# Second-layer attention in two key parts with a running maximum, inputs contiguous for each load, and new orders of work

## The edit

Layer 1's attention has eight steps in place of four: each group of four heads once for keys 0 to 255 (c = 0) and once for keys 256 to 511 (c = 1). A step of part 0 does the whole of peaks, maximum, scores, exponential and values for its keys, and its sums stay in a tile "kept". A step of part 1 takes its peaks against queries that already carry the first maximum, so it finds by how much the maximum rises; "drop" is that rise, "fade" its exponential, "spread" brings it to the layout of the sums by 16 small matmuls, and "merge" multiplies the kept sums by it and adds the new ones. The host lays each load's bytes out contiguously (chunks of the MLP weights, the parts of the QKV weights), rows that go to all partitions are repeated 128 times in DRAM, and the load of layer 0's Q and K weights and that of the rope tables are each cut in two. All engine assignments and orders of pieces are new (the tables ELSEWHERE and ORDER), with 33 pieces of warm matmuls for 38: before, 14 of them stand at places 405 to 559 of the order, between layer 0's last norm and the first scores of layer 1; after the change 5 stand at places 400 to 425, and none from there to the end of layer 1's attention. In the new ORDER the eight exponentials of part 0 stand at places 507 to 578, among the last pieces of layer 0's MLP and layer 1's keys of half 1, and those of part 1 at 609 to 669.

```diff
-NWARM = 38
-STEPS = [(u, qh, g) for u in range(LAYERS) for qh in query_halves(u) for g in range(NQ)]
-TURNED = [n for n, step in enumerate(STEPS) if step == (step[0], 0, 0)]
+NWARM = 33
+STEPS = [(0, qh, g, 0) for qh in query_halves(0) for g in range(NQ)] + [(1, 0, g, c) for c in range(2) for g in range(NQ)]
+FIRST_1 = 2 * NQ
+TURNED = [STEPS.index((0, 0, 0, 0)), STEPS.index((1, 0, 0, 1))]
...
-LOADS = ("cond_b", "cond", "x0", "x1", "ada0", "col", "eye", "qk0", "x2", "x3", "trig", "unit", "v0", "row_v", "ada1", "ada2",
-         "grow", "row", "proj0", "t1", "t2")
+LOADS = ("cond_b", "x0", "x1", "ada0", "col", "eye", "k0", "trig0", "x2", "x3", "unit", "q0", "trig1", "v0", "cond", "row_v",
+         "ada1", "ada2", "grow", "row", "proj0", "t1", "t2")
...
+def last_step(u, qh):
+    return step_of(u, qh, NQ - 1, u)
+def before(n):
+    return n - NQ if STEPS[n][3] else None
...
-def key_parts(u):
-    return range(1 + u)
-def keys_of(u, c):
-    n = L // len(key_parts(u))
-    return slice(c * n, (c + 1) * n)
-def peak_pieces(n, c):
-    return [piece for m in range(4) for piece in (("pe", "peaks", n, m, c), ("dve", "reduce", n, m, c))]
+def keys_of(n):
+    u, _, _, c = STEPS[n]
+    return tokens_of(c) if u else slice(0, L)
+def tokens_of(h):
+    return slice(h * TH, (h + 1) * TH)
+def output_before(n):
+    return [i for i in range(1, n, 2) if STEPS[i][3] == STEPS[i][0]][-1]
+def score_tiles(n):
+    return range(2 if STEPS[n][0] else 4)
+def value_tiles(n):
+    return range(TT if STEPS[n][0] else T)
...
         if u and h == 0:
-            pieces += [piece for n in range(step_of(1, 0, 0), len(STEPS)) for piece in peak_pieces(n, 0)]
+            pieces += [piece for g in range(NQ) for piece in step_pieces(step_of(1, 0, g, 0))]
...
 def step_pieces(n):
-    pieces = peak_pieces(n, key_parts(STEPS[n][0])[-1])
+    u, _, _, c = STEPS[n]
+    pieces = [piece for m in range(4) for piece in (("pe", "peaks", n, m), ("dve", "reduce", n, m))]
     if n in TURNED:
-        pieces += [("dve", "top", n)] * STEPS[n][0] + [("pe", "row", n), ("dve", "put", n), ("act", "put", n)]
+        pieces += [("dve", "top", n)] * u + [("pe", "row", n), ("dve", "put", n), ("act", "put", n)]
     else:
         pieces += [("dve", "top", n), ("sp", "top_row", n)]
-    for m in range(4):
+    if c:
+        pieces += [("dve", "drop", n), ("act", "fade", n), ("pe", "spread", n)]
+    for m in score_tiles(n):
         pieces += [("pe", "scores", n, m), ("act", "exp", n, m)]
         if m % 2:
             pieces += [("pe", "values", n, m - 1), ("pe", "values", n, m)]
     pieces.append(("dve", "lanes", n))
-    if n % 2:
+    if c:
+        pieces.append(("dve", "merge", n))
+    if n % 2 and c == u:
         pieces += [("dve", "recip", n), split("scale", n), ("dve", "back", n)]
     return pieces
...
-        half_top = sb("half_top", [P, NQ, 2 * QUAD], F32R)
+        half_top = sb("half_top", [P, NQ, BLOCK], F32R)
+        drops = sb("drops", [P, 2, 2 * QUAD])
+        fades = sb("fades", [P, 2, 2 * QUAD])
+        kept = sb("kept", [P, NQ, NB, BLOCK])
...
+        def weights_at(n, m):
+            return 2 * (n % 2) + m if STEPS[n][0] else m
+        def top_slot(n):
+            u, _, g, c = STEPS[n]
+            if u and c == 0:
+                return half_top[:, g, :], None
+            earlier = [i for i in range(n) if i % 2 == n % 2 and (STEPS[i][0] == 0 or STEPS[i][3])]
+            return top[:, n % 2, :], earlier[-1] if earlier else None
...
+        def row_free(n):
+            return [done("pe", "scores", before(n), 1)] if before(n) else []
...
-                        "qk0": lambda: [w[:, 0:PROJ[0]].rearrange("p (k n) -> p k n", k=KC)[:, :, 0:2 * C]
-                                        for w in (wf, w_f32)],
...
-                    sp.dma_start(stage[c % NSTAGE][:, :], w_split[:, c * CHUNK:(c + 1) * CHUNK]
+                    sp.dma_start(stage[c % NSTAGE][:, :], w_split[c]
...
+                        if before(n):
+                            pe.wait_ge(*top_landed(before(n)))
...
-                        t = 2 * tp + s
+                        t = 2 * (c if u else tp) + s
...
+                def spread(n):
+                    rooms("spread", n)
+                    pe.wait_ge(*done("act", "fade", n))
+                    bank = place("spread", n)
+                    for b in range(P // BLOCK):
+                        for h in range(QUAD):
+                            at = (h % 2) * QUAD + h // 2 * TT
+                            last = nc.tensor.matmul(bank[BLOCK * h:BLOCK * (h + 1), b:NB:P // BLOCK],
+                                                    eye[:, BLOCK * b:BLOCK * (b + 1)], fades[:, n % 2, at:at + TT],
+                                                    start=True, stop=True)
+                    last.then_inc(signal["pe", "spread"], 1)
...
-                        last = nc.tensor.matmul(ps_o[32 * h:32 * h + HD + 1, n % 2, :], va[:, t, QUAD * g + h, :],
-                                                pr[:, 2 * tp + h // 2, h % 2, s, :], start=(t == 0), stop=(t == T - 1))
+                        last = nc.tensor.matmul(ps_o[32 * h:32 * h + HD + 1, n % 2, :], va[:, TT * c + t, QUAD * g + h, :],
+                                                pr[:, weights_at(n, 2 * tp + h // 2), h % 2, s, :],
+                                                start=(t == 0), stop=(t == value_tiles(n)[-1]))
...
+                    to, _ = top_slot(n)
+                    if c:
+                        r = to[:, 0:2 * QUAD]
+                        ins = nc.vector.scalar_tensor_tensor(r, r.bitcast(F32), 0.0, half_top[:, g, 0:2 * QUAD].bitcast(F32),
+                                                             ALU.min, ALU.add)
                         if n in TURNED:
...
+                def drop(n):
+                    _, _, g, _ = STEPS[n]
+                    ve.wait_ge(*done("dve", "top", n))
+                    if before(n) - 2 >= FIRST_1:
+                        ve.wait_ge(*done("act", "fade", n - 2))
+                    to, _ = top_slot(n)
+                    nc.vector.tensor_tensor(drops[:, n % 2, :], to[:, 0:2 * QUAD].bitcast(F32),
+                                            half_top[:, g, 0:2 * QUAD].bitcast(F32), ALU.subtract
+                                            ).then_inc(signal["dve", "drop"], 1)
+                def merge(n):
+                    _, _, g, _ = STEPS[n]
+                    ve.wait_ge(*done("dve", "lanes", n))
+                    ve.wait_ge(*done("pe", "spread", n))
+                    first = kept[:, g, :, 0:HD + 1]
+                    step(nc.vector.tensor_tensor(first, first, place("spread", n)[:, 0:NB].unsqueeze(2).to_broadcast(
+                        [P, NB, HD + 1]), ALU.mult))
+                    settled()
+                    second = lanes[:, n % 2, :, 0:HD + 1]
+                    nc.vector.tensor_tensor(second, second, first, ALU.add).then_inc(signal["dve", "merge"], 1)
...
+                    to = lanes[:, n % 2]
+                    if u and c == 0:
+                        to = kept[:, g]
+                    elif n >= 2:
+                        ve.wait_ge(*done_split("scale", output_before(n)))
+                    nc.vector.transpose(to.rearrange("p j d -> p (j d)"), ps_o[:, n % 2, :]
+                                        ).then_inc(signal["dve", "lanes"], 1)
...
+                    if n >= FIRST_1 + 2:
+                        ac.wait_ge(*done("pe", "values", n - 2, 1))
+                    elif n:
+                        ac.wait_ge(*done("pe", "values", min(n, FIRST_1) - 1, weights_at(n, m) // 2 * 2 + 1))
                     else:
                         ac.wait_ge(*done("dve", "mod_0", 1))
                         ac.wait_ge(*done("pe", "gates"))
                         ac.wait_ge(*done("pe", "net_1"))
-                    nc.scalar.activation(pr[:, m].rearrange("p e s t -> p e (s t)"), pair_of("scores", n, m)[:, :, :],
-                                         ACT.Exp, scale=SCALE).then_inc(signal["act", "exp"], 1)
+                    nc.scalar.activation(pr[:, weights_at(n, m)].rearrange("p e s t -> p e (s t)"),
+                                         pair_of("scores", n, m)[:, :, :], ACT.Exp, scale=SCALE
+                                         ).then_inc(signal["act", "exp"], 1)
+                def fade(n):
+                    ac.wait_ge(*done("dve", "drop", n))
+                    if before(n) - 2 >= FIRST_1:
+                        ac.wait_ge(*done("pe", "spread", n - 2))
+                    nc.scalar.activation(fades[:, n % 2, :], drops[:, n % 2, :], ACT.Exp, scale=SCALE
+                                         ).then_inc(signal["act", "fade"], 1)
...
     w_split = np.concatenate([t(a[L0 + "fc1_w"].T), t(a[L0 + "fc2_w"].T), t(a[L1 + "w_fo"]), t(a[L1 + "w_fc"])],
-                             axis=1)
+                             axis=1).reshape(P, NCHUNK, CHUNK).transpose(1, 0, 2)
```

(126 more changed lines are left out.)

231 lines of the change are left out of this document (94 added, 137 removed), and 51 rows, old and new, of the table ORDER.

## What the kernel has to compute

```python
# layer 0
ada = silu(cond) @ ada_w.T + ada_b
g1, g2, s1, s2, sh1, sh2 = split(ada, 6)
h = _ln(x) * (1.0 + s1) + sh1
q, k, v = h @ qkv_w.T + qkv_b            # 16 heads of 16
q = q * cos + rotate_half(q) * sin       # and k
attn = softmax(q @ k.T / sqrt(16))
x = x + (attn @ v @ proj_w.T + proj_b) * g1
h2 = _ln(x) * (1.0 + s2) + sh2
x = x + (gelu(h2 @ fc1_w.T + fc1_b) @ fc2_w.T + fc2_b) * g2
# layer 1
shift1, scale1, shift2, scale2 = split(swiglu(cond @ w_t1 + b_t1) @ w_t2 + b_t2, 4)
h = _rmsnorm(x, g1) * (1.0 + scale1) + shift1
x = x + mha(h, w_qkv, b_qkv, w_ao, b_ao, 16)     # rope on q and k, softmax
h = _rmsnorm(x, g2) * (1.0 + scale2) + shift2
x = x + swiglu(h @ w_fc + b_fc) @ w_fo + b_fo
```

## Where the time went without the edit

| quantity | value |
|---|---|
| time, median of 3 runs (lowest, highest) | 209.76 us (207.19, 215.91) |
| the profiled execution's own time | 209.56 us |
| its span on the slowest core (all cores) | 207.8 us (199.5 to 207.8) |
| PE busy | 185.1 us, 89% |
| DVE busy | 144.7 us, 70% |
| ACT busy | 91.3 us, 44% |
| POOL busy | 83.6 us, 40% |
| moved by DMA | 13.40 MB |

### Profiler output for the unedited kernel

One profiled execution on the slowest core, in us unless ns is written; L12 is line 12 of the kernel. 1 busy time (PEld: TensorE's weight loads), 2 busy tenths in 40 slices (PEclk: granted clock), 3 DMA queues, 4 the chain that ended last, 5 costly groups with the idle time before them and its releaser, 6 DMA issues.

```text
span 207.8 us, 4245 instructions; the slowest of 8 cores (199.5 to 207.8 us)
## 1 busy us (share of the span) xinstructions
PE 185.1 (89%) x1548; PEld 130.8 (63%) x1548; DVE 144.7 (70%) x287; ACT 91.3 (44%) x124; POOL 83.6 (40%) x101
## 2 busy tenths in 40 slices
PE   5378999798899999999998899998899999688996
PEld 4156877484454445557796599865656545358995
DVE  3553899959979998969277358888885556473432
ACT  3011345101577877688710256413315599232420
POOL 1215479279502095447412755531460021020541
PEclk9856999886999999999999999999965899999999
DMA  4899941220003003432101000200110031000001
GB/s 96 184 324 297 298 166 24 77 82 24 0 4 101 6 1 101 127 132 62 42 3 50 0 0 3 50 0 3 50 52 3 1 105 54 0 0 3 0 3 50
DMA packets 7012, 13.40 MB, mean 65 GB/s; under 512 B 1488, under 2 KB 2896, under 8 KB 6736
## 3 DMA queue, kind: packets, MB, share of 16 engines
q1 hardware_dynamic: 6992, 13.13, 21.4%
HBM read 12.83 MB, written 0.26 MB: 63 GB/s over the span
## 4 chain that ended last, share of the span: by engine, by line
PE 53%; issue 20%; DVE 14%; DMA 6%; POOL 4%; ACT 1%; SPq 1%; DVEq 0%; POOLq 0%
PE ring L869 10%; PE ps_b L892 7%; DVE top L1073 7%; PE ring L739 6%; PE ps_o L838 5%; PE ring L785 4%; PE ring L804 4%; PE ring L679 3%; DMA eye<-in_ident 3%; DMA stage<-in_w_split 3%; PE ring L768 2%; DVE pr L949 2%; PE ps_b L710 2%; PE ps_b L869 2%; POOL wl L1567 2%
## 5 line engine op out<-in xcount | busy, mean ns | idle before, releaser
L1361 ACT ACTIVATE pr<-ring 128x1024 f32<-128x1024 f32 x48 | 47.3, 1030 | 14.8 <-PE ring L804 13.5
L1073 DVE TENSOR_REDUCE top<-ring 128x2 fp32r<-128x1024 f32 (+1 forms) x48 | 48.3, 1035 | 6.6 <-PE ring L785 6.5
L785 PE MATMUL ring<-kt,qt 64*128 64x512 f32 (+1 forms) x128 | 25.2, 428 | 4.0 <-DVE turned L1050 1.5
L838 PE MATMUL ps_o<-pr,va 128*17 128x256 f32 x384 | 26.4, 382 | 1.1 <-ACT pr L1361 1.0
L1473 POOL TENSOR_TENSOR rstd<-mv,minus_half 128x1 f32<-128x1 f32 x14 | 8.3, 601 | 39.9 <-DVE mv L1016 25.6
L1567 POOL TENSOR_TENSOR wl<-stage,wh 128x512 fp32r<-128x512 f32 x16 | 21.0, 1325 | 7.5 <-ACT wh L1388 6.3
L804 PE MATMUL ring<-qt,kt 64*128 64x256 f32 x192 | 22.2, 323 | 2.0 <-DVE top L1073 1.1
L804 PEld LDWEIGHTS ring<-qt,kt 64*128 64x128 f32 x192 | 14.5, 190 | 15.1 <-DVE top L1073 5.3
L785 PEld LDWEIGHTS ring<-kt,qt 64*128 64x128 f32 x128 | 12.2, 205 | 13.9 <-issue 4.9
L679 PE MATMUL ring<-zeros 128*128 128x512 f32 x52 | 19.0, 497 | 2.2 <-DVE top L926 2.2
L1532 POOL CAST wh<-stage 128x512 fp32r<-128x512 f32 x15 | 9.5, 638 | 18.9 <-DMA stage<-in_w_split 18.6
(11 more groups left out here) (165 smaller groups left out, 371.3 us busy)
## 6 DMA issues: line engine op xcount, KB each, us to landing
stage<-in_w_split SPq DMA_DIRECT2D x20, 256.0 KB, 2.7
pr<-in_w_ada SPq DMA_DIRECT2D x2, 512.0 KB, 7.9
wf<-in_w_t SPq DMA_DIRECT2D x1, 1024.0 KB, 16.4
wf<-in_w_f SPq DMA_DIRECT2D x1, 1024.0 KB, 5.1
row<-in_rows SPq DMA_DIRECT2D x1, 640.0 KB, 11.2
qt<-top_t SPq DMA_DIRECT2D x40, 1.0 KB
xs<-in_x SPq DMA_DIRECT2D x4, 128.0 KB, 5.8
wf<-in_w_f SPq DMA_DIRECT2D x1, 512.0 KB, 9.1
```

The lines of the kernel that those rows point to most:

```text
L785: last = nc.tensor.matmul(found[:, e, :], qt[rows, qh, g, a, t * P:(t + 1) * P], kt[rows, g, a, keys_of(u, c)], start=True, stop=True)
L838: last = nc.tensor.matmul(ps_o[32 * h:32 * h + HD + 1, n % 2, :], va[:, t, QUAD * g + h, :], pr[:, 2 * tp + h // 2, h % 2, s, :], start=(t ...
L1073: nc.vector.tensor_reduce(to.rearrange("p (e c) -> p e c", e=2)[:, :, a * TT + t], found_of(n, m, c), AX_X, ALU.max, negate=True).then_inc ...
L1361: nc.scalar.activation(pr[:, m].rearrange("p e s t -> p e (s t)"), pair_of("scores", n, m)[:, :, :], ACT.Exp, scale=SCALE).then_inc(signal ...
```

## Forecast, written ahead of the run

The prediction took a chain through layer 1's attention, with exponentials waiting for the maximum over all keys, to set the end. It summed 209.8 - 4.5 - 1.3 - 2 = 202.0 us, range 196.5 to 208.5.

## On the chip

The edit cost 4.9% of the run time.

The changed kernel took 219.65 us (217.05 to 230.34), against 209.15 us (207.19 to 215.91) before. The ratio is 1.0487, with a 95% interval of 1.0249 to 1.0724: it is slower. In part of the runs of every kernel the cores of one die are granted a lower clock and the time is longer; the ratios leave such runs out, the medians don't. The profiled execution took 220.24 us, with a span of 218.5 us on the slowest core.

What follows compares the result with a forecast made beforehand.

Steps and rivals of the forecast that it cites:

- For the start, where smaller loads let layer 0's keys begin sooner, I take 1 us: At the kernel's start, smaller loads were to let layer 0's keys begin sooner: an estimated gain of 1 us.
- Another 1 us for the new order of layer 0: In layer 0, the new order of pieces was to gain an estimated 1 us.
- 8.2 - 2.8 - 0.9 = 4.5 us off the path: Layer 1's attention: eight exponentials moved ahead, 8.2 us, less 2.8 for drops and merges and 0.9 for the crowded part before.
- The estimate for drops and merges: Layer 1's attention, part 1: VectorE's new drops and merges cost 0.7 us a step, 2.8 us, estimated from a 0.45 us transpose.
- The crowded part ahead: Before part 1 of layer 1's attention, where part 0 adds four transposes, 1.8 us, to a busy VectorE: charged 0.9 us.
- Another 2.5 us if the stretch at half clock gets shorter, of which I take half.: Around 156 to 162 us, where TensorE runs at half clock: a possible gain of 2.5 us, counted as 1.3.
- The way to the other side: VectorE takes added work one for one, 4.6 us; clock stays at half, 3 us; layer 0's order loses: 211 us; slower 0.10.

## Looking back

### Why the prediction was wrong

The prediction was 202.0 us (196.5 to 208.5), with a chance of 0.10 for slower. The kernel took 219.65 us, 4.9% more than before. Kernels are compared below "at equal clock", by the median span of the cores whose mean granted TensorE clock was 0.955 or more; in this way the kernel before took 202.15 us and the changed one 210.4 us, 8.25 us more. The main cause is the place of one load. The conditioning vector, 1 KB, was loaded second before and fifteenth after. ScalarE's silu of it then ran at 15.09 us in place of 4.09, VectorE stood idle for 8.03 us behind it, and layer 0's first modulation came at 18.16 us in place of 13.23. With this load alone put back to second place, the changed kernel took 205.9 us at equal clock in place of 210.4, which is 4.5 of the 8.25 us. With this load alone moved back in the kernel before, that kernel took 4.4% more (ratio 1.0443, 1.0269 to 1.0617). Point by point:

- **"For the start, where smaller loads let layer 0's keys begin sooner, I take 1 us", a gain.** This is the step that failed most. It counted the loads that got smaller and not the one that moved back, and it named no row for the start. The stretch to the first modulation grew by 4.9 us on core 0. What should have been asked of each load that moves is which engine's queue its first reader stands in, and what stands behind that reader. ScalarE and VectorE take their instructions in order in these traces: VectorE's silu waited 8.03 us, and the modulation coefficients behind it only came after it. The Trainium skill, Perfetto Trace Analysis, section "Tensor Engine Instruction (MATMUL, LD_WEIGHTS)", says that ACT, DVE and GPSIMD are strict FIFO; these traces agree, with waits of 8.03 us and, with the load moved in the kernel before, of 13.11 us, in which VectorE did nothing, although the statistics behind it could run early (in the changed kernel, where they stand ahead of silu, they ran at 4.60 us). The start did have a gain in it, of more than 1 us and for another reason: with the load put back, the first exponential came at 44.4 us (median of the eight cores), against 50.0 before, and with the second product of layer 1's conditioning network also put back ahead of it, as before, only at 50.3 us.
- **"Another 1 us for the new order of layer 0", a gain.** It was a loss, which took back all that the start had won. With the load put back, 3.75 us of the 8.25 are left at equal clock. The changed kernel with the old order up to the end of layer 0's attention took 204.4 us there, so about 1.5 us (205.9 less 204.4, a rough difference) belong to the rest of the new order of the start and of layer 0. From the first to the last exponential of layer 0 the eight cores need 52.2 to 53.7 us, against 45.4 to 46.0 before. In that stretch TensorE now does the network's second product, for 4.6 us on core 0 (71.7 to 76.3), which took 3.8 us ahead of the attention before. On every core of both kernels TensorE's clock is granted at 0.50 during it or from at most 0.1 us behind its end: on core 0 from 41.1 to 44.5 us before, ahead of the first exponential, and from 74.4 to 81.2 us after, in the middle of the attention. In the changed kernel the attention took 52.2 us on the two cores with 3.4 us of it at 0.50, and 53.6 to 53.7 us on the six with 6.8. Moving the product ahead of the attention in the changed order didn't help: 208.6 us at equal clock against 205.9. Why the order of before hides it better isn't settled.
- **"8.2 - 2.8 - 0.9 = 4.5 us off the path" for the two-part attention.** The mechanism is there, with VectorE's work as its limit, and the size is not. On cores at full clock the time from the last keys to the last output fell from 25.7 to 23.4 us, 2.3 us and not 5.4 (8.2 - 2.8). Only six of the eight exponentials of part 0 got ahead of the last keys. VectorE has 18.29 us of work in this stretch before and 18.58 after, and TensorE's fell from 22.37 to 16.92 us; that VectorE now sets the stretch is read from these busy times, and no run tests it. The estimate for drops and merges held: on core 2 of the changed kernel with the load put back they take 0.14 and 0.60 us a step, and 0.7 was taken. The crowded part ahead, charged at 0.9 us, took 2.0 us more (14.4 to 16.4), with VectorE busy for 14.72 of 16.4 us. The stretch before that, from layer 0's last exponential to the last residual of its MLP, was put at nothing and took 1.4 us more (39.2 to 40.6). So the whole tail cost 1.3 us (103.94 to 105.27 us from layer 0's last exponential to VectorE's last instruction) in place of a gain of 4.5.
- **"Another 2.5 us if the stretch at half clock gets shorter, of which I take half."** Not found. The 10.4 us of matmuls on zeros that the step names lie between 138 and 187 us; in the window at half clock, 156 to 162 us, there are 2.2 us of them. Before, three of the eight cores were granted 0.50 between the last keys and the last output, for 3.4 to 10.2 us; after, all eight were, between 170 and 192 us, for 3.4 to 10.2 us. Four cores, the slowest among them, were also granted 0.81 in most of the time from 127 us on, which no core of the kernel before was in its trace: their tail took 111.9 to 113.0 us, and that of the others 106.5 to 107.0. Which part of the change did that, if any, stays open; the 8.25 us are there at equal clock.
- **The way to the other side** that was named (VectorE takes the added work one for one, matmuls on zeros are missed, 211 us) had the right sign for VectorE's part but not the main cause.
- **The contiguous inputs** changed little that can be seen: on core 0 the x tiles took 5.4 us from issue to landing after and 5.8 before, the ada loads 7.9 and 8.1. No run isolates them.

What is left open is how the 3.75 us that the load doesn't explain split exactly. At equal clock the two-part tail costs 2.25 us with the order of before ahead of it and 1.0 us with the new one; the traces at full clock give 1.7 us (one core) and 1.3 us for it.

### What to carry to other kernels

When a diff draws the order of loads anew, go down the list for the loads that moved back, the smallest first. A 1 KB load whose reader stands early in the queue of an engine can hold all that stands behind it; put such loads first, or their readers later. The Trainium skill, DMA: Bandwidth & Descriptors, section "Rules for kernel authors", advises to issue a DMA early and wait on its semaphore late; here the change issued it 6.9 us later while its first reader stayed ScalarE's second computation, and the kernel lost 4.5 us at equal clock.

Before crediting a stretch with work taken off one engine, compare it with the busy time of the others there: 5.73 us less on ScalarE (17.25 to 11.52, at full clock) shortened the stretch by 2.3 us, and VectorE kept its 18 us of work. Then look at the stretches to which the work is moved: here they grew by 1.4 and 2.0 us.

### What the runs showed of the hardware

The time from issue to landing of a DMA of 1 KB was 2.7 us as the second load of the kernel before and 1.8 us as the second of the changed one, and 7.0 and 7.1 us as the fifteenth and thirteenth, behind loads of 16 to 512 KB: its place in the list cost it twice, by the issue and by the way to landing.

A long wait at the start went with a lower clock. With the load moved back in the kernel before, core 0's TensorE was granted 0.50, 1.2 GHz, from 9.2 to 26.3 us, and in the kernel before from 10.3 to 13.8 us; from 12 to 18 us it was busy for 0.20 us, and from 18 to 24 us, still at 0.50, for 4.79 us.

The clock also fell where TensorE wasn't idle. On core 0 of the changed kernel it was busy for all of the 2.7 us from the start of the network's second product (32 weight loads, each with a matmul of one column) to the fall at 74.4 us. On all eight cores of that kernel the clock fell from 2.7 to 3.8 us after the start of this product.
